# More of the first FFN inside a sequential recurrence on eight Trainium2 cores

## The chip, the cores and the metric

The kernel runs as one program on the 8 cores of one Trainium2 chip. Each core computes one of the 8 batch entries; nothing is exchanged between them. The metric is the device time of the slowest core, in microseconds (us). Each core has a tensor engine (PE; its weight loads are listed as PEld), a vector engine (DVE), a scalar engine (ACT), GpSimd (POOL) and SyncE (SP), which issues the transfers here.

## The reference, cut to what matters

For one batch entry (S = 256 steps, D = 512 channels), the first part is a recurrence of 128 partitions x 4 channels, advanced once per token by a four-stage Runge-Kutta step; its state after step t is token t of the input of an FFN:

```python
def _derivative(q, p, drive, coupling, bias):
    i_couple = jnp.tanh(q) @ coupling.T
    dq = q - q ** 3 / 3.0 - p + drive + i_couple + bias
    dp = EPSILON * (q + ALPHA - BETA * p)
    return (dq, dp)
...
up_gate = jnp.einsum('bsd,hd->bsh', x, W1)      # x: the 256 states, H = 2048
up_lin = jnp.einsum('bsd,hd->bsh', x, W3)
hidden = jax.nn.silu(up_gate) * up_lin
hidden = fwht(hidden)                            # Walsh-Hadamard transform over 2048
out = jnp.einsum('bsh,dh->bsd', hidden, W2)
```

The FFN's output is added to x. An attention over the channels and a mixture of 8 experts follow; the change doesn't touch them.

## The kernel before, in words

`oscillator` is the recurrence, `ffn` the rest of the first FFN, then come `attention` and `experts`. Each ends before the next begins.

**A step of the recurrence.** Stages s = 0 to 3 of step t hand the state through PSUM (`osc_state`). In each stage ACT computes tanh (L295) and square (L298) in two halves (h = 0, 1); DVE forms the small difference of the tanh from a reference value, `delta` (L419); PE multiplies it by the 16-bit coupling, 16 products of 48 columns (L178), and adds the correction `phi` (L183) for each half, which DVE's `change` (L428) has prepared. PE waits for `phi_ready`, ACT for `state_ready`. The large part of the coupling, for the next step's reference tanh `Th`, is `couple_main` (L211): 32 products of 64 columns, in three portions, behind stages 0, 1 and 2 (`MAIN = (0, 8, 20, 32)`: 8, 12, 12). Products on zeros (`warm_up`, L218) fill PE behind stage 0 (256 columns) and behind stage 3 (384 + 256).

**The end of stage 3 on DVE** (`last_stage`): `ND` = main sums + drive of the next step (L537), M (L539), then, after a wait for ND, `late` (L541), then, after a wait for late, the seed (L544), which DVE writes to PSUM. The next stage's difference (L419) is queued behind it.

**POOL's loop** for step t: it waits for `q_ready` (both halves of DVE's clip, L444), R = q x factors (L579), `cube[:, 0]` (L582, raises `now_ready`), R += W (L584, raises `r_ready`), the state's two 16-bit parts into X (L586, L587), `before` (L589) in stage 3, `line` (L591), `base` (L594), and the two operations of W (L569, L570). DVE's `second_stage` (stage 1) waits for `now_ready` before its first phi, for `r_ready` before its first operation on R (L432), and has its second phi behind that.

**Spare work.** `spare(t, s)` puts at most one wide operation of DVE (128 columns per partition) behind the row operations of stages 1 and 2. It is the low part of the up weights (L398, stage 2 of steps 2 to 129), one of the 256 butterflies of the Hadamard transform folded into the down weights (L385, `RD`, stage 1 from step 4, from step 130 also stage 2), or an operation of the early FFN. From step 130 on, the FFN's 16 blocks of 128 hidden channels, for tokens 0 to 127, are projected on PE behind stage 3 (four products of 128 columns a step), one block in 7 steps (`GATE_EVERY = 7`). The result after the small Hadamard transform (`mix0`) is kept.

**The FFN behind the recurrence** (`ffn`) runs over 16 blocks. For each one PE projects tokens 128 to 255 (24 products of 128 columns, L647), transforms them (L656, L657), and multiplies both token halves by the down weights (6 products of 512 columns, L664); ACT and DVE split that block of the down weights into two 16-bit parts (L698, L731). Two residual additions (L751) end it. POOL prepares the attention's weights meanwhile (`prepare`).

**Transfers.** SP issues coupling, condition, bias, identities, drive, then the weights, in that order (`prefetch`). Coupling and drive have buffers of their own (`coupS`, `Dr`).

Of the kernel before, what the change touches and what calls it, by code (L numbers as in the profile page):

```python
# [6 lines left out]
ALU = mybir.AluOpType  # L7
# [5 lines left out]
P = 128  # L13
B, S, D = 8, 256, 512
DC = D // P
H = 2048
# [34 lines left out]
MAIN = (0, 8, 20, 32)  # L51
# [3 lines left out]
GROUPS = 32  # L55
COLS = D // GROUPS
# [3 lines left out]
GATE_FIRST, GATE_EVERY = 130, 7  # L60
# [17 lines left out]
def oscillator(nc, drive, cond, bias, coup, ident, X, prefetch, RD, in_down, stage, in_up, WU, wu_lo, had, mix0):  # L78
    with ExitStack() as ctx:
# [8 lines left out]
        warm = ctx.enter_context(nc.psum_tensor("osc_warm", [P, 512], F32))  # L88
# [30 lines left out]
        setup_act, setup_dve, setup_nd, setup_pe = sem("setup_act"), sem("setup_dve"), sem("setup_nd"), sem("setup_pe")  # L119
# [3 lines left out]
        main_ready = sem("main_ready")  # L123
# [6 lines left out]
        gu_done, gate_tanh, hf_ready, hid_hi, hid_ready = (sem("gu_done"), sem("gate_tanh"), sem("hf_ready"),  # L130
# [21 lines left out]
        def gate_at(t):  # L152

            n = t - GATE_FIRST
            return divmod(n, GATE_EVERY) if 0 <= n < GATE_EVERY * (HC + 1) else (None, None)

        half = [slice(0, 2), slice(2, 4)]
        block = ctx.enter_context(nc.Block())

        @block.sync  # L160
        def _(sp):
            sp.dma_start(coupS[:], coup).then_inc(in_coup, 16)
# [4 lines left out]
            sp.dma_start(Dr[:], drive).then_inc(in_drive, 16)  # L167
# [3 lines left out]
        def _(pe):  # L171
# [34 lines left out]
            def couple_main(t, first, last):  # L206

                tiles = [(wp, k, m) for wp in (1, 0) for k in range(DC) for m in range(DC)]
                for n in range(first, last):
# [3 lines left out]
                                    stop=(n == len(tiles) - 1), skip_group_check=True)  # L213
                if last == len(tiles):
                    ins.then_inc(main_ready, 1)

            def warm_up(columns):
                return pe.matmul(warm[:, 0:columns], zero[:, 0:P], zero[:, 0:columns], start=True, stop=True)  # L218

            def project_early(hc, n):  # L220

                which, third = n // 3, n % 3
                products = [(wp, xp, k) for wp, xp in ((0, 0), (1, 0), (0, 1)) for k in range(DC)]
                for n in range(DC * third, DC * third + DC):
                    wp, xp, k = products[n]
                    last = pe.matmul(gu_ps[:, which * EARLY:(which + 1) * EARLY], WU[:, hc, which, wp, k * P:(k + 1) * P],
                                     X[:, xp, k, 0:EARLY], start=(n == 0), stop=(n == 3 * DC - 1), skip_group_check=True)
                if which and third == 2:
                    last.then_inc(gu_done, 1)

            def transform_early(hc):
                pe.wait_ge(hid_ready, hc + 1)
                pe.matmul(had_ps[:, 0:EARLY], HAD[:], hid[:, 0, :], start=True, stop=False)
                pe.matmul(had_ps[:, 0:EARLY], HAD[:], hid[:, 1, :], start=False, stop=True).then_inc(had_done, 1)
# [12 lines left out]
            for t in range(S):  # L247
                hc, at = gate_at(t)
                for s in range(STAGES):
                    couple(t, s)  # L250
                    if s == 0:
                        warm_up(256)
# [4 lines left out]
                    elif s < 3:  # L257
                        warm_up(384)
                    elif t < LAST:
                        filled = False  # L260
                        if hc is not None and hc < HC and at < 6:
                            if hc == 0 and at == 0:
                                pe.wait_ge(x_ready, EARLY)
                            if at == 0:
                                pe.wait_ge(wu_lo, 8 * (hc + 1))
                            project_early(hc, at)
                            filled = True
# [1089 lines left out]
```

## Time and profile before

| | us |
|---|---|
| median of 3 runs (lowest, highest) | 1314.87 (1309.78, 1318.65) |
| the profiled execution, its own time | 1315.94 |
| its span on the slowest core (core 5) | 1314.2 |
| its spans on the other cores | 1291.7 to 1311.2 |

A span reaches from the first to the last instruction of a core. Times in the rows are counted from the start of the span of core 5. In a timeline row the first number is the start, the second the time taken, and "x12" means that 12 instructions are merged.

### The profile page before, as it was taken

The page shows a single profiled execution, that of the slowest core. Times are in us where ns is not written, and L with a number is a line of the kernel's source. Part 1 is how long each engine was busy: PE and PEld are TensorE (multiplying, and loading weights), DVE is VectorE, ACT ScalarE, POOL GpSimd, SP SyncE. Part 2 cuts the span into 40 slices and gives each one's busy share as a digit, 9 for nine tenths or more (in the row PEclk, how much of TensorE's full clock was granted, in tenths as well). Part 3 has the DMA queues.
Part 4 walks back from the last instruction along what each step waited for, and adds up shares of the span by engine and source line. Part 5 has one row for each costly group of instructions (what it writes and reads, how often), then busy time and mean ns, then how long its engine had stood idle before and what let it go on. Part 6 is the DMA issues. An engine that isn't in the chain of part 4 may idle for free. (4 is left out here: it accounts for less than half of the span.)

```text
span 1314.2 us, 81327 instructions; the slowest of 8 cores (1291.7 to 1314.2 us)
## 1 busy us (share of the span) xinstructions
PE 1246.0 (95%) x30053; PEld 1049.0 (80%) x30053; DVE 1194.7 (91%) x12180; ACT 574.6 (44%) x4566; POOL 547.9 (42%) x2618
## 2 busy tenths in 40 slices
PE   8999999999999989999999999999999988699898
PEld 6788888888888878888888888888888864456665
DVE  6999999999999989999999999999999974687775
ACT  4444444444444434444444444444444343577542
POOL 2445555555555445554455554555544440011100
PEclk9999999999999999999999999999999999765688
DMA  3310000000000020000000000000000001940000
GB/s 103 99 54 21 21 20 21 21 21 21 21 21 21 20 71 5 5 4 5 5 5 4 5 5 5 4 5 5 5 5 4 5 3 44 295 174 2 1 1 17
DMA packets 13024, 38.52 MB, mean 29 GB/s; under 512 B 3664, under 2 KB 8528, under 8 KB 11856
## 3 DMA queue, kind: packets, MB, share of 16 engines
q1 hardware_dynamic: 12624, 33.32, 8.4%
q8 instruction: 235, 3.85, 1.2%
q14 instruction: 165, 1.35, 0.3%
HBM read 30.70 MB, written 2.62 MB: 25 GB/s over the span
## 5 line engine op out<-in xcount | busy, mean ns | idle before, releaser
L178 PE MATMUL osc_state<-osc_Tl,osc_CW 128*128 128x48 f16 x16384 | 618.0, 184 | 26.4 <-issue 5.5
L178 PEld LDWEIGHTS osc_state<-osc_Tl,osc_CW 128*128 128x128 f16 x16384 | 507.9, 96 | 132.2 <-DVE osc_Tl L419 91.8
L295 ACT ACTIVATE osc_T<-osc_state 128x2 f32<-128x2 f32 x2046 | 329.4, 172 | 603.3 <-PE osc_state L183 603.3
L211 PE MATMUL osc_main<-osc_Th,osc_CW 128*128 128x64 f16 x8192 | 376.7, 192 | 3.8 <-DVE osc_CW L345 3.0
L183 PE MATMUL osc_state<-osc_phi,osc_ID 128*128 128x2 f16 x2048 | 332.2, 172 | 2.8 <-DVE osc_phi L428 1.8
L298 ACT ACTIVATE osc_square<-osc_state 128x2 f32<-128x2 f32 x2046 | 324.6, 167 | 0.0
L419 DVE TENSOR_TENSOR osc_Tl<-osc_T,osc_Th 128x2 f16<-128x2 f32 x2048 | 310.4, 157 | 8.3 <-ACT osc_T L295 7.8
L211 PEld LDWEIGHTS osc_main<-osc_Th,osc_CW 128*128 128x128 f16 x8192 | 313.6, 97 | 4.5 <-DVE osc_CW L345 3.5
L424 DVE SCALAR_TENSOR_TENSOR osc_cube<-osc_square,osc_state 128x2 f32<-128x2 f32 x1536 | 226.3, 149 | 0.0
L183 PEld LDWEIGHTS osc_state<-osc_phi,osc_ID 128*128 128x128 f16 x2048 | 195.8, 96 | 14.3 <-DVE osc_phi L428 4.0
L589 POOL TENSOR_TENSOR osc_before<-osc_cube,osc_R 128x4 f32<-128x4 f32 x256 | 59.4, 232 | 330.8 <-DVE osc_R L432 330.8
L432 DVE SCALAR_TENSOR_TENSOR osc_R<-osc_state,osc_R 128x4 f32<-128x4 f32 x1536 | 184.6, 152 | 1.0 <-issue 0.6
L428 DVE TENSOR_TENSOR osc_phi<-osc_cube 128x2 f16<-128x2 f32 x1024 | 151.4, 153 | 0.9 <-DVE osc_cube L424 0.6
L218 PE MATMUL osc_warm<-osc_zero 128*128 128x256 f16 (+2 forms) x601 | 145.8, 292 | 0.0
L183 PE MATMUL osc_state<-osc_diff,osc_ID 128*128 128x2 f16 x512 | 87.3, 171 | 0.0
L435 DVE SCALAR_TENSOR_TENSOR osc_state<-osc_cube,osc_R 128x4 f32<-128x4 f32 x512 | 83.3, 163 | 2.2
L428 DVE TENSOR_TENSOR osc_phi<-osc_cubic,osc_base 128x2 f16<-128x2 f32 x512 | 83.9, 167 | 0.0
L594 POOL TENSOR_TENSOR osc_base<-osc_cube,osc_line 128x4 f32<-128x4 f32 x255 | 51.4, 202 | 77.6 <-DVE osc_cube L424 77.6
L428 DVE TENSOR_TENSOR osc_phi<-osc_cube,osc_before 128x2 f16<-128x2 f32 x512 | 76.2, 154 | 1.0 <-issue 1.0
L455 DVE SCALAR_TENSOR_TENSOR osc_diff<-osc_q,osc_line 128x2 f16<-128x2 f32 x512 | 75.8, 148 | 0.0
L450 DVE SCALAR_TENSOR_TENSOR osc_cubic<-osc_square,osc_q 128x2 f32<-128x2 f32 x510 | 73.4, 147 | 0.1
L444 DVE TENSOR_SCALAR osc_q<-osc_state 128x2 f32<-128x2 f32 x510 | 72.5, 146 | 0.4 <-ACT osc_square L298 0.2
(174 smaller groups left out, 1958.8 us busy)
## 6 DMA issues: line engine op xcount, KB each, us to landing
stage<-w_up SPq DMA_DIRECT2D x16, 512.0 KB, 4.2
RU<-moe_up SPq DMA_DIRECT2D x4, 2048.0 KB, 23.1
RD<-moe_down SPq DMA_DIRECT2D x1, 4096.0 KB, 42.7
RD<-w_down SPq DMA_DIRECT2D x1, 3584.0 KB, 15.8
qk<-qkv_qkp SPq DMA_DIRECT2D x16, 128.0 KB, 2.4
osc_coupS<-coup SPq DMA_DIRECT2D x1, 1024.0 KB, 5.9
wst<-w_qkv SPq DMA_DIRECT2D x1, 768.0 KB, 8.6
osc_Dr<-drive SPq DMA_DIRECT2D x1, 512.0 KB, 6.8
```

What stands on the lines that cost most here:

```text
L178: return pe.matmul(state[:, 2 * par + m // 2, o:o + WARM], CW[:, 0, k, m * P:(m + 1) * P], Tl[:, par, k:k + 1].to_broadcast([P, WARM]), st ...
L183: return pe.matmul(bank_half(par, h), ID[:], changes[:, half[h]], start=False, stop=False, skip_group_check=True)
L211: ins = pe.matmul(main_ps[:, m * LANE:m * LANE + 64], CW[:, wp, k, m * P:(m + 1) * P], Th[:, t % 2, k:k + 1].to_broadcast([P, 64]), start= ...
L218: return pe.matmul(warm[:, 0:columns], zero[:, 0:P], zero[:, 0:columns], start=True, stop=True)
L295: act.activation(T[:, 1 + t % 2 if s == 0 else 0, half[h]], source(h), ACT.Tanh, scale=unit).then_inc(tanh_ready, 1)
L298: act.activation(square[:, half[h]], source(h), ACT.Square, scale=(FINE * unit ** 3 / 3) ** 0.5).then_inc(square_ready, 1)
L419: dve.tensor_tensor(Tl[:, s % 2, half[h]], T[:, 1 + t % 2 if s == 0 else 0, half[h]], Th[:, t % 2, half[h]], ALU.subtract).then_inc(delta_ ...
L424: return dve.scalar_tensor_tensor(cube[:, s % 2, half[h]], square[:, half[h]], -linear * UNIT[s - 1], bank_half(1 - s % 2, h), ALU.add, AL ...
L428: dve.tensor_tensor(phi[:, half[h]], now[:, half[h]], then[:, half[h]], ALU.subtract).then_inc(phi_ready, 1)
L432: return dve.scalar_tensor_tensor(halves(out), bank(1 - s % 2), factor * UNIT[s - 1], halves(row), ALU.mult, ALU.add)
L435: dve.scalar_tensor_tensor(bank(1 - s % 2), halves(now), -IDW, halves(rest), ALU.mult, ALU.add).then_inc(seed_ready, 1)
L455: dve.scalar_tensor_tensor(diff[:, half[h]], now_q[:, half[h]], -(DIFF + FINE) * UNIT[3], line[:, half[h]], ALU.mult, ALU.add).then_inc(di ...
```

## The change

- The down weights' split (ACT `split_down_high`, DVE `split_down_low`) moves into the recurrence, steps 132 to 196; the FFN's own split is gone. All butterflies must be done by then, so DVE does two a step from step 4: `spare` is now also called in stage 0, between `part` (L478) and the seed of stage 0.
- The early FFN takes 4 steps for a block (`GATE_EVERY = 4`), with products behind stage 0 and stage 3, in place of the zero products. The down product of tokens 0 to 127 follows, from step 138, block by block (6 products of 256 columns each), into `acc0`. From step 203 tokens 128 to 191 are projected and transformed too, 3 steps for a block, with 64 columns.
- `ffn` is left with 64 tokens (192 to 255) and with the down product of tokens 128 to 255.
- `couple_main` is portioned 6, 14, 12, and two small products of the drive (16-bit parts `DrS`, prepared before step 0) are added behind the last portion. `late` reads the sums directly; ND becomes a copy behind the seed, for POOL alone (`nd_ready`).
- POOL's loop begins on `phi_ready` of stage 0 (both halves) instead of `q_ready`.
- Coupling and drive are loaded into parts of `RD`, in rows of 512 and 256 bytes. The first transfer of the down weights has 8 groups of columns instead of 4.

```diff
-MAIN = (0, 8, 20, 32)
+MAIN = (0, 6, 20, 32)
...
-GATE_FIRST, GATE_EVERY = 130, 7
+GATE_FIRST, GATE_EVERY = 130, 4
+LATER = 192
+LATER_FIRST, LATER_EVERY = 203, 3
+SPLIT_FIRST = 133
+DOWN_FIRST = 138
...
-        Dr = sb("Dr", [P, S, DC])
-        coupS = sb("coupS", [P, DC * D])
+        DrS = sb("DrS", [P, 2, S, DC], F16)
+        coupS = RD[:, :, D - P:D]
+        Dr = RD[:, :, D - P - S * DC // HC:D - P].rearrange("p a (t k) -> p a t k", k=DC)
...
                 if last == len(tiles):
+                    if t == 1:
+                        pe.wait_ge(drive_split, 2)
+                    if t:
+                        for part in range(2):
+                            ins = pe.matmul(main_sums, ID[:], DrS[:, part, t], start=False, stop=(part == 1),
+                                            skip_group_check=True)
                     ins.then_inc(main_ready, 1)
...
+            def fill_first(t):
+                n, at = gate_at(t)
+                c, phase = divmod(t - DOWN_FIRST, GATE_EVERY)
+                if 0 <= c < HC and phase == 0:
+                    down_early(c, 0, 2)
+                elif n is not None and n < HC and at:
+                    project_early(n, 8 * at - 4, 8 * at)
+                elif n is not None and n >= HC and at == 1:
+                    project_early(n, 8, 16)
+                else:
+                    warm_up(256, t)
...
+            act.wait_ge(setup_act, 4)
+            act.activation(DrS[:, 0].rearrange("p (a t) k -> p a t k", a=HC), Dr, ACT.Copy, scale=-1 / IDW).then_inc(drive_split, 1)
...
+            dve.scalar_tensor_tensor(DrS[:, 1].rearrange("p (a t) k -> p a t k", a=HC), Dr, -1 / IDW,
+                                     DrS[:, 0].rearrange("p (a t) k -> p a t k", a=HC), ALU.mult, ALU.subtract).then_inc(drive_split, 1)
...
-                elif (s == 1 or t >= GATE_FIRST) and t >= 4 and own.level < BUTTERFLY * GROUPS:
+                elif s < 2 and t >= 4 and own.level < BUTTERFLY * GROUPS:
                     butterfly()
...
                 n = own.mark(dve.scalar_tensor_tensor(part[:], now_q, (KEEP[0] - PULL[0] + CS) * UNIT[3], W[:, 0],
                                                       ALU.mult, ALU.add))
+                spare(t, 0)
                 own.wait(n)
                 seed(0, cubic[:], part[:])
...
-                n_nd = own.mark(dve.tensor_tensor(ND[:], main_sums, Dr[:, t + 1], ALU.add))
+                n = own.mark(dve.scalar_tensor_tensor(late[:], cube[:, 1], -IDW, main_sums, ALU.mult, ALU.add))
                 own.wait(n_m)
                 dve.tensor_scalar(M[:], Mu[:], CS * (SHIFT + CLAMP), CS * (SHIFT - CLAMP), ALU.min, ALU.max).then_inc(m_ready, 1)
-                own.wait(n_nd)
-                n = own.mark(dve.scalar_tensor_tensor(late[:], cube[:, 1], -IDW, ND[:], ALU.mult, ALU.add))
                 own.wait(n)
                 dve.wait_ge(m_ready, t + 2)
                 dve.tensor_tensor(bank(0), halves(late[:]), halves(M[:]), ALU.add).then_inc(seed_ready, 1)
+                dve.tensor_copy(ND[:], main_sums).then_inc(nd_ready, 1)
...
-                pool.wait_ge(q_ready, t + 1)
+                pool.wait_ge(phi_ready, 2 * STAGES * t + 2)
                 n = own.mark(pool.tensor_tensor(row, q[:, t % 2].unsqueeze(1).to_broadcast([P, 6, DC]), of_q[:], ALU.mult))
...
-    N = S - EARLY
+    N = S - LATER
...
-                for tt, hidden in enumerate((mix0[:, c], mix[:, c % 2])):
-                    for n, (hp, wp) in enumerate(((0, 0), (0, 1), (1, 0))):
-                        last = pe.matmul(acc_ps[tt][:, :], hidden[:, hp, :], WD[:, c, wp, :],
-                                         start=(c == 0 and n == 0), stop=(c == HC - 1 and n == 2), skip_group_check=True)
+                for n, (hp, wp) in enumerate(((0, 0), (0, 1), (1, 0))):
+                    last = pe.matmul(acc1[:, :], mixL[:, c, hp, :], WD[:, c, wp, :],
+                                     start=(c == 0 and n == 0), stop=(c == HC - 1 and n == 2), skip_group_check=True)
...
-            def down_high(c):
-                act.activation(WD[:, c, 0], RD[:, c], ACT.Copy, scale=WS).then_inc(down_hi, 1)
...
-            def down_low(c):
-                dve.wait_ge(down_hi, c + 1)
-                dve.scalar_tensor_tensor(WD[:, c, 1], RD[:, c], WS, WD[:, c, 0], ALU.mult, ALU.subtract).then_inc(down_lo, 1)
```

## Rows read from the trace of the kernel before

**Rows 1.** Stages: stretch, length, busy us (instructions) of engines, granted clock, DMA share, GB/s.

```profile
13.30:1052.30 1039.00, 1008.30 (x28100) 890.46 (x28098) 1004.94 (x11713) 432.53 (x4273) 518.14 (x2556) 1.00 0.06 17
1052.30:1103.10 50.80, 45.00 (x512) 32.57 (x512) 32.31 (x82) 19.62 (x65) 15.77 (x10) 1.00 0.01 3
1103.10:1314.20 211.10, 183.55 (x1384) 121.91 (x1384) 153.97 (x366) 116.00 (x219) 13.80 (x48) 0.71 0.26 83
```

**Rows 2.** Timeline of ACT, one step: start, duration, engine, line, operation, names, shapes.

```profile
1011.28 0.17 ACT L295 ACTIVATE osc_T<-osc_state 128x2 f32<-128x2 f32 x1 [0.55 <-PE osc_state L183]
...
1012.49 0.17 ACT L295 ACTIVATE osc_T<-osc_state 128x2 f32<-128x2 f32 x1 [0.82 <-PE osc_state L183]
```

**Rows 3.** Timeline of PE in the FFN behind the recurrence, one block.

```profile
1090.19 0.83 PE L647 MATMUL ffn_gate<-X,WU 128*128 128x128 f16 x12
...
1091.64 0.81 PE L664 MATMUL ffn_acc<-ffn_WD,mix 128*128 128x512 f16 x3
...
1092.94 0.83 PE L647 MATMUL ffn_gate<-X,WU 128*128 128x128 f16 x12
```

**Rows 4.** Timeline of PE in the same step as rows 2.

```profile
1012.56 0.41 PE L211 MATMUL osc_main<-osc_Th,osc_CW 128*128 128x64 f16 x8
...
1013.38 0.53 PE L211 MATMUL osc_main<-osc_Th,osc_CW 128*128 128x64 f16 x12
1013.83 0.35 PE L178 MATMUL osc_state<-osc_Tl,osc_CW 128*128 128x48 f16 x7
```

**Rows 5.** Timeline of DVE in the FFN behind the recurrence.

```profile
1063.05 3.18 DVE L727 TENSOR_TENSOR ffn_hid<-ffn_hf,ffn_hid 128x128 f16<-128x128 f32 x1
...
1101.76 1.29 DVE L751 SCALAR_TENSOR_TENSOR x<-ffn_acc,xres 128x512 f32<-128x512 f32 x2 [2.00 <-PE ffn_acc L664]
```

**Rows 6.** Timeline of ACT before the first step.

```profile
10.47 2.71 ACT L285 ACTIVATE osc_Dr<-osc_Dr,osc_biasM 128x256 f32<-128x256 f32 x4 [1.52 <-DMA osc_Dr<-drive]
```

**Rows 7.** Timeline of DVE before the first step.

```profile
8.59 2.29 DVE L345 SCALAR_TENSOR_TENSOR osc_CW<-osc_coupS,osc_CW 128x2048 f16<-128x2048 f32 x1 [0.65 <-ACT osc_CW L277]
```

**Rows 8.** Timeline of DVE in the same step as rows 2.

```profile
1011.26 0.16 DVE L541 SCALAR_TENSOR_TENSOR osc_late<-osc_cube,osc_ND 128x4 f32<-128x4 f32 x1
1011.45 0.17 DVE L544 TENSOR_TENSOR osc_state<-osc_late,osc_M 128x4 f32<-128x4 f32 x1
1011.54 0.15 DVE L419 TENSOR_TENSOR osc_Tl<-osc_T,osc_Th 128x2 f16<-128x2 f32 x1
...
1012.03 0.19 DVE L428 TENSOR_TENSOR osc_phi<-osc_cubic,osc_base 128x2 f16<-128x2 f32 x1
...
1012.21 0.15 DVE L428 TENSOR_TENSOR osc_phi<-osc_cubic,osc_base 128x2 f16<-128x2 f32 x1
...
1013.06 0.15 DVE L432 SCALAR_TENSOR_TENSOR osc_R<-osc_state,osc_R 128x4 f32<-128x4 f32 x1
1013.13 0.15 DVE L428 TENSOR_TENSOR osc_phi<-osc_cube 128x2 f16<-128x2 f32 x1
```

**Rows 9.** Timeline of POOL in the same step as rows 2.

```profile
1011.97 0.23 POOL L579 TENSOR_TENSOR osc_R<-osc_q,osc_of_q 128x24 f32<-128x24 f32 x1
1012.28 0.22 POOL L582 TENSOR_TENSOR osc_cube<-osc_cubic,osc_R 128x4 f32<-128x4 f32 x1
1012.45 0.21 POOL L584 TENSOR_TENSOR osc_R<-osc_R,osc_W 128x12 f32<-128x12 f32 x1
```

**Rows 10.** Timeline of DVE in a step with two wide operations.

```profile
256.43 0.28 DVE L385 TENSOR_TENSOR RD<-osc_level 128x128 f32<-128x128 f32 x1
256.63 0.16 DVE L435 SCALAR_TENSOR_TENSOR osc_state<-osc_cube,osc_R 128x4 f32<-128x4 f32 x1
...
257.36 0.28 DVE L398 SCALAR_TENSOR_TENSOR WU<-stage,WU 128x128 f16<-128x128 f32 x1
```

**Rows 11.** Timeline of POOL in the same step as rows 10.

```profile
257.45 0.24 POOL L589 TENSOR_TENSOR osc_before<-osc_cube,osc_R 128x4 f32<-128x4 f32 x1 [1.25 <-DVE osc_R L432]
```

**Rows 12.** L589 in 20 late steps: duration in ns min/median/max, first and last start.

```profile
L589 POOL TENSOR_TENSOR osc_before<-osc_cube,osc_R x20: 198/198/246, 962.1 to 1038.6; 128x4 f32<-128x4 f32 x20
```

More of the change, by code:

```diff
@@ L55 @@
 GROUPS = 32
+FIRST_GROUPS = 8
 COLS = D // GROUPS
@@ L75, in wait, with oscillator @@
         self.eng.wait_ge(self.sem, n)
[L78 removed]
+def oscillator(nc, drive, cond, bias, coup, ident, X, prefetch, RD, in_down, stage, in_up, WU, wu_lo, had, mix0, mixL, WD, acc0):
     with ExitStack() as ctx:
@@ L220, in project_early @@
[L220 to L229, printed above, removed]
@@ new lines, in couple_main, with warm_up, project_early @@
+                    ins.then_inc(main_ready, 1)
+            def warm_up(columns, t=0):
+                return pe.matmul(acc0[:, 0:columns], zero[:, 0:P], zero[:, 0:columns], start=(t <= DOWN_FIRST),
+                                 stop=True, skip_group_check=True)
+            def project_early(n, first, last):
+                w = tokens(n)
+                products = [(which, wp, xp, k) for which in range(2) for wp, xp in ((0, 0), (1, 0), (0, 1)) for k in range(DC)]
+                for i in range(first, last):
+                    which, wp, xp, k = products[i]
+                    ins = pe.matmul(gu_ps[:, which * w:(which + 1) * w], WU[:, n % HC, which, wp, k * P:(k + 1) * P],
+                                    X[:, xp, k, 0:EARLY] if n < HC else X[:, xp, k, EARLY:LATER],
+                                    start=(i % (3 * DC) == 0), stop=(i % (3 * DC) == 3 * DC - 1), skip_group_check=True)
+                if last == len(products):
+                    ins.then_inc(gu_done, 1)
@@ new lines, in transform_early, with down_early @@
+            def transform_early(n):
+                w = tokens(n)
+                pe.wait_ge(hid_ready, n + 1)
+                pe.matmul(had_ps[:, 0:w], HAD[:], hid[:, 0, 0:w], start=True, stop=False)
+                pe.matmul(had_ps[:, 0:w], HAD[:], hid[:, 1, 0:w], start=False, stop=True).then_inc(had_done, 1)
+            def down_early(c, first, last):
+                products = [(cols, hp, wp) for cols in range(2) for hp, wp in ((0, 0), (0, 1), (1, 0))]
+                if first == 0:
+                    pe.wait_ge(wd_lo, 4 * (c + 1))
+                    pe.wait_ge(mix_ok, c + 1)
+                for i in range(first, last):
+                    cols, hp, wp = products[i]
+                    pe.matmul(acc0[:, cols * 256:cols * 256 + 256], mix0[:, c, hp, :], WD[:, c, wp, cols * 256:cols * 256 + 256],
+                              start=(c == 0 and i == 0), stop=(c == HC - 1 and i == 5), skip_group_check=True)
@@ new lines, in gate, with hidden @@
+            def gate(n):
+                w = tokens(n)
+                dve.wait_ge(gate_tanh_done, n + 1)
+                own.gated = own.mark(dve.scalar_tensor_tensor(gated[:, 0:w], thS[:, 0:w], 1.0, gu_ps[:, 0:w], ALU.add, ALU.mult))
+            def hidden(n):
+                w = tokens(n)
+                own.wait(own.gated)
+                dve.scalar_tensor_tensor(hf[:, 0:w], gated[:, 0:w], 0.5 / (WS * WS), gu_ps[:, w:2 * w],
+                                         ALU.mult, ALU.mult).then_inc(hf_ready, 1)
```

263 lines of the change are left out of this document (159 added, 104 removed).

## The prediction

> **What bounds the kernel now.** I read the page first, then the table by stage on the slowest core, from which every number below is [rows 1]: the recurrence takes 1039.0 us of 1314.2, the first FFN behind it 50.8 us, everything later 211.1 us at a mean granted clock of 0.71. The change touches only the first two and what precedes them.
>
> The timeline of one undisturbed step near the end of the recurrence, where no spare work is done, shows that no engine is full for long: four stages follow each other as a loop of ScalarE tanh, VectorE difference, 11 products, correction, tanh. The first tanh of stage 0 starts at 1011.28, that of stage 1 at 1012.49, which is 1.21 us [rows 2], out of a mean of 1039.0 / 256 = 4.06 for a step [rows 1]. Work beside that loop is free only where it fits. So for each edit I ask whether it lies in the loop.
>
> **The FFN behind the recurrence.** One of its 16 blocks takes 2.75 us of TensorE, from 1090.19 to 1092.94: six 512-column products of 0.216 us (1091.64 to 1092.94), and 26 of 128 columns [rows 3]. The change leaves 64 tokens and one of two token halves of the down product. A 64-column product costs 0.030 us: twelve of them take 0.12 more than eight [rows 4]. A block becomes 24 x 0.030 + 0.06 + 3 x 0.216 = 1.43 us, 16 of them 22.9 against 44.0. Of the 50.8 us, 44.0 are these products, 1.29 the two residuals at the end [rows 5]; 5.5 are the start and stalls. They do not go away with the down split: `hidden_low` (L727), which remains, once took 3.18 us [rows 5], and POOL's ten preparing operations fill 15.8 us of the stage [rows 1]. I keep 5.5 (bounds 3 and 8). New time: 22.9 + 5.5 + 0.7 = 29.1, a gain of **21.7 us** (19 to 24). DVE's four operations of 64 tokens and ScalarE's three are shorter than the 1.43 us block, so TensorE stays the bound.
>
> **Before the first step.** The drive must now be scaled on ScalarE (2.71 us in four operations, as before [rows 6]), then split into two 16-bit parts: 1024 elements on ScalarE, then 1024 on VectorE. The coupling's low part, 2048 elements, took 2.29 on VectorE [rows 7], so each is about 1.15, both ahead of the first seed: **+2.4 us** with the copy's waits. Coupling and drive now land in 512- and 256-byte pieces; I allow up to 2 more.
>
> **Stage 0 gains.** Before, `late` started at 1011.26 because it waited for `ND`, the seed at 1011.45, the first difference at 1011.54 [rows 8]. Now `late` reads the sums directly, in ND's place, so one wait of about 0.1 in front of the seed goes: it moves to about 1011.34 (an estimate from these rows). The difference is then set by its tanh, 1011.28 + 0.17 + 0.03 = 1011.48. Through the second half 0.04 of these 0.06 us survive. Then the first phi, at 1012.03, lasted 0.19, where the second lasted 0.15: POOL's L579 had begun 0.06 before it [rows 8, 9]. POOL now waits for phi instead of q, so that collision goes: another 0.04. Sum: stage 0 is 0.08 shorter, and its last phi starts at 1012.13 instead of 1012.21. The two drive products (0.03 each) lie in stage 2 behind 12 main products with 0.08 of room, shown by the gap of stage 1 (12 products from 1013.38, next tile at 1013.83 [rows 4]).
>
> **Stage 1 gives it back.** POOL's wait moved past phi. Behind it are queued, in order, L579, L582 (now_ready) and L584 (r_ready); VectorE's stage 1 waits for both. Before, L579 started at 1011.97 and L584 ended at 1012.66, while VectorE asked for it at 1013.06: 0.40 of slack [rows 8, 9]. Now L579 starts at 1012.13 + 0.15 + 0.08 (a wake-up allowance; L582 starts 0.08 after L579's end [rows 9]) = 1012.36, L584 ends 0.69 later at 1013.05, and VectorE, which would ask at 1012.98, gets it at 1013.08. The second phi is queued right behind: 1013.15, against 1013.13 before. The two halves of stage 2 follow it, so a step without spare work is again **as long as before**. The gain of stage 0 is used up. Fourteen main products instead of 12 in stage 1 take 0.43 us and still just fit.
>
> **Spare work.** A wide operation (128 columns) in stage 1 pushes the seed by 0.20 and was hidden: 256.43, then the seed at 256.63 [rows 10]. With the row operations 0.02 to 0.10 later, the same operation pushes stage 2's first difference about 0.02 beyond its tanh: +0.02 in 64 steps of the down split, 1.3 us; the 64-token ones are short and cost nothing.
> In 128 steps (4 to 131) there is now a second butterfly, in stage 0 behind `part`. In VectorE's own order it fits: the seed goes from `part` + 0.19 to + 0.27, still ahead of the tanh of stage 1. But it starts 0.01 us ahead of L579, now at the head of the critical POOL chain. What such an overlap costs POOL is in the trace: L589 took 0.24 us where VectorE's wide L398 began 0.09 ahead of it, and has a median of 0.198 where nearly no step has one [rows 10 to 12]. So at least 0.05; if POOL is let in at the same point of the wide operation, starting 0.08 earlier costs 0.13. The row is the nearest thing, the offset argues for more; I take 0.09. Each such step: 0.02 + 0.09 = 0.11, times 128 = **+14.1 us** (9 to 19). The early down products (four of 256 columns, half of 0.216 each, 0.43 us) equal stage 3's window, projections (0.22) and transform are below it: nothing.
>
> **Sum.** -21.7 + 2.4 + 14.1 + 1.3 = -3.9. The profiled execution took 1315.94 (span 1314.2), the median of three runs is 1314.87; so 1311. With 0.05 in place of 0.09 it is 1306, with 0.13 it is 1316.
>
> **A rule on that overlap.** The trace shows a POOL operation lengthened by 0.05 us under a two-input VectorE operation [rows 10 to 12]. The Trainium skill, SBUF — State Buffer, Who interferes with whom, says that a VectorE instruction with two SBUF inputs and a GpSimd one that reads SBUF exclude each other, the later one blocking until the first finishes. By that rule the trace agrees that there is a collision, but L589 waited 0.05 and not the 0.19 that were left of the wide operation.
>
> **Rivals.**
> - *No collision.* L579 or the butterfly is shifted enough to miss the other. Then the 128 steps cost nothing: 1314.9 - 21.7 + 2.4 = 1296. For it: the two start 0.01 apart, and small shifts decide; against it: a 0.28 operation beside one of 0.23 nearly always overlaps.
> - *The POOL chain does not bind.* If r_ready comes 0.1 earlier than my addition, 0.08 stays in each of 255 steps: 20.4 more, 1275. For it: only 0.10 decides. Against it: all its terms are rows.
> - *The whole wide operation is waited for.* L579 loses 0.27 instead of 0.09, a step 0.29: 37 us in 128 steps, 1334. It makes the kernel slower from a wait of 0.12 on. For it: the 3.18 us [rows 5]; against it: [rows 11, 12]. This is what the rule above would do if it held to the letter.
> - *POOL is first.* The butterfly waits for L579 (0.23), seed and stage 1 follow 0.18 beyond the old time: about 1321.
>
> **How the numbers follow.** Forecast (1306 to 1316) 0.44; no collision 0.18; POOL chain not binding 0.13; whole wait 0.12; POOL first 0.08; the rest, a start or stalls much dearer, 0.05. The range, 1273 to 1323, leaves out the whole wait and part of the rest. About 1% (13 us) is what a measurement of this kernel can tell from no change. Faster by more: 0.18 + 0.13 + 0.04 from good luck in the FFN's stalls = 0.35. Slower by more: 0.12 + 0.01 = 0.13. Within: 0.52.
>
> **What would show it.** The FFN stage at 27 to 32 us; first tanh of step 0 at 15 to 17 us; tanh to tanh of stage 0 at 1.13 instead of 1.21, and the second stage-1 phi of VectorE starting right after the operation that waits for L584, with idle before it named POOL osc_R; in steps 4 to 131 L579 at 0.27 to 0.36 us and a step 0.07 to 0.15 us longer than one after step 250. If VectorE never idles for POOL, or L579 stays at 0.23, the sum is wrong, and the time is one of the lower two.

## The result: 1348.4 us, slower than before

| | before | after |
|---|---|---|
| median of runs on the same chip (lowest, highest) | 1312.32 (1309.52, 1318.65), 4 runs | 1348.35 (1346.62, 1349.27), 4 runs |
| ratio, 95% interval | 1 | 1.0266 [1.0223, 1.0309] |
| the profiled execution, its own time | 1315.94 | 1348.66 |
| its span on the slowest core | 1314.2 (core 5) | 1346.9 (core 2) |

The forecast was 1311 with a range of 1273 to 1323. It was wrong: the kernel is 36 us slower. Executions of every kernel here come in a fast and a slower state; ratios compare the fast ones alone and medians take all, so the two need not agree exactly, and e2 below has too few fast ones for a ratio.

The table by stage of the changed kernel answers to [rows 1]; the columns are the same.

```profile
15.50:1113.90 1098.40, 1045.85 (x29044) 924.97 (x29042) 1039.34 (x11842) 452.49 (x4385) 535.81 (x2555) 1.00 0.06 17
1113.90:1141.50 27.60, 23.35 (x464) 16.95 (x464) 16.69 (x66) 8.58 (x49) 14.22 (x10) 1.00 0.02 5
1141.50:1346.80 205.30, 182.34 (x1384) 124.10 (x1384) 153.30 (x366) 116.85 (x219) 13.88 (x48) 0.70 0.27 85
```

The FFN fell from 50.8 to 27.6 us (forecast 29.1). The first tanh comes 2.2 us later (15.5 against 13.3); the first seed, of which the forecast's +2.4 spoke, comes 3.4 later, and the 1.1 between the two lies in step 0. But the recurrence grew from 1039.0 to 1098.4: +59.4, where the forecast had +15.4. With -5.8 in the untouched rest, on another core, that is -23.2 + 2.2 + 59.4 - 5.8 = 32.6, the difference of the two spans (32.7). So nearly all that went wrong lies inside the recurrence.

Cut at the starts of each stage's first tanh, the median step looks as follows. Rows further down are the experiments. "Late" is steps 205 to 247, without butterflies in stage 0; "early" is steps 60 to 129, with them.

| us | stage 0 | 1 | 2 | 3 | late step | early step |
|---|---|---|---|---|---|---|
| before | 1.204 | 0.921 | 0.926 | 0.933 | 3.985 | 3.986 |
| after | 1.260 | 1.037 | 0.927 | 0.932 | 4.155 | 4.291 |
| e1: POOL on q again | 1.295 | 0.921 | 0.927 | 0.933 | 4.077 | 4.083 |
| e2: old `late` chain again | 1.164 | 1.033 | 0.927 | 0.933 | 4.057 | 4.196 |
| e3: both | 1.205 | 0.923 | 0.927 | 0.933 | 3.988 | 3.994 |
| e9: kernel before, POOL on phi | 1.166 | 1.034 | 0.927 | 0.933 | 4.060 | 4.061 |

The three excesses are 0.056 in stage 0 and 0.116 in stage 1 of every step, 0.17 x 255 = 43 us, and 0.136 more in each of 128 early steps, 17 us. Together 61, about the 59.4 of the recurrence. The excess of the early steps lies in stage 1 (1.162 instead of 1.037) and, with 0.010, in stage 2.

### The profile page after: what moved, and what is told of

Same layout as the page of the kernel before. It is cut to its first block and busy times, and to the rows that moved or that the text cites. A ratio compares the mean times of both kernels' runs of the same rounds, so it can differ in the third digit from the quotient of the medians.

```text
span 1346.9 us, 83580 instructions; the slowest of 8 cores (1321.0 to 1346.9 us)
## 1 busy us (share of the span) xinstructions
PE 1261.5 (94%) x30947; PEld 1070.6 (79%) x30947; DVE 1212.8 (90%) x12293; ACT 585.3 (43%) x4663; POOL 564.3 (42%) x2618
## 5 line engine op out<-in xcount | busy, mean ns | idle before, releaser
L204 PE MATMUL osc_state<-osc_Tl,osc_CW 128*128 128x48 f16 x16384 | 647.4, 184 | 47.4 <-DVE osc_Tl L555 12.4
L204 PEld LDWEIGHTS osc_state<-osc_Tl,osc_CW 128*128 128x128 f16 x16384 | 518.4, 96 | 139.8 <-DVE osc_Tl L555 126.8
L555 DVE TENSOR_TENSOR osc_Tl<-osc_T,osc_Th 128x2 f16<-128x2 f32 x2048 | 306.6, 154 | 6.7 <-ACT osc_T L365 5.9
L568 DVE SCALAR_TENSOR_TENSOR osc_R<-osc_state,osc_R 128x4 f32<-128x4 f32 x1536 | 185.4, 152 | 1.1 <-issue 0.4
L564 DVE TENSOR_TENSOR osc_phi<-osc_cube 128x2 f16<-128x2 f32 x1024 | 158.4, 158 | 14.0 <-POOL osc_cube L718 0.5
L715 POOL TENSOR_TENSOR osc_R<-osc_q,osc_of_q 128x24 f32<-128x24 f32 x256 | 78.1, 305 | 119.8 <-DVE osc_phi L564 119.8
L250 PE MATMUL acc<-osc_zero 128*128 128x256 f16 (+2 forms) x521 | 125.6, 298 | 0.0
L707 POOL TENSOR_TENSOR osc_W<-osc_W,osc_ND 128x12 f32<-128x12 f32 x256 | 53.7, 210 | 64.4 <-DVE osc_ND L680 60.0
L679 DVE TENSOR_TENSOR osc_state<-osc_late,osc_M 128x4 f32<-128x4 f32 x255 | 54.5, 214 | 27.3 <-DVE osc_M L676 1.1
L586 DVE SCALAR_TENSOR_TENSOR osc_cubic<-osc_square,osc_q 128x2 f32<-128x2 f32 x510 | 78.9, 158 | 0.1
L564 DVE TENSOR_TENSOR osc_phi<-osc_cube,osc_before 128x2 f16<-128x2 f32 x512 | 76.0, 154 | 1.1 <-issue 1.1
```

What stands on the lines that cost most here:

```text
L204: return pe.matmul(state[:, 2 * par + m // 2, o:o + WARM], CW[:, 0, k, m * P:(m + 1) * P], Tl[:, par, k:k + 1].to_broadcast([P, WARM]), st ...
L250: return pe.matmul(acc0[:, 0:columns], zero[:, 0:P], zero[:, 0:columns], start=(t <= DOWN_FIRST), stop=True, skip_group_check=True)
L555: dve.tensor_tensor(Tl[:, s % 2, half[h]], T[:, 1 + t % 2 if s == 0 else 0, half[h]], Th[:, t % 2, half[h]], ALU.subtract).then_inc(delta_ ...
L564: dve.tensor_tensor(phi[:, half[h]], now[:, half[h]], then[:, half[h]], ALU.subtract).then_inc(phi_ready, 1)
L568: return dve.scalar_tensor_tensor(halves(out), bank(1 - s % 2), factor * UNIT[s - 1], halves(row), ALU.mult, ALU.add)
L586: ins = dve.scalar_tensor_tensor(cubic[:, half[h]], square[:, half[h]], SMAX, now_q[:, half[h]], ALU.min, ALU.mult)
```

## What the profile after shows

**Stage 0.** ScalarE's timeline of one late step of the changed kernel, the answer to [rows 2], gives the two tanh starts, 1.27 apart.

```profile
1096.52 0.17 ACT L365 ACTIVATE osc_T<-osc_state 128x2 f32<-128x2 f32 x1 [0.54 <-PE osc_state L209]
...
1097.79 0.17 ACT L365 ACTIVATE osc_T<-osc_state 128x2 f32<-128x2 f32 x1 [0.76 <-PE osc_state L209]
```

VectorE's timeline of the same step answers to [rows 8]. L674 is now `late`, L676 M, L679 the seed, L680 the copy ND, L555 the difference, L586 the cubic term that phi needs, L564 phi and L568 the row operation.

```profile
1096.31 0.15 DVE L674 SCALAR_TENSOR_TENSOR osc_late<-osc_cube,osc_main 128x4 f32<-128x4 f32 x1
1096.38 0.17 DVE L676 TENSOR_SCALAR osc_M<-osc_Mu 128x4 f32<-128x4 f32 x1
1096.66 0.21 DVE L679 TENSOR_TENSOR osc_state<-osc_late,osc_M 128x4 f32<-128x4 f32 x1
1096.79 0.15 DVE L680 COPY osc_ND<-osc_main 128x4 f32<-128x4 f32 x1
1096.86 0.14 DVE L555 TENSOR_TENSOR osc_Tl<-osc_T,osc_Th 128x2 f16<-128x2 f32 x1
...
1097.13 0.17 DVE L586 SCALAR_TENSOR_TENSOR osc_cubic<-osc_square,osc_q 128x2 f32<-128x2 f32 x1
...
1097.37 0.15 DVE L564 TENSOR_TENSOR osc_phi<-osc_cubic,osc_base 128x2 f16<-128x2 f32 x1
...
1097.51 0.15 DVE L564 TENSOR_TENSOR osc_phi<-osc_cubic,osc_base 128x2 f16<-128x2 f32 x1
...
1098.35 0.21 DVE L564 TENSOR_TENSOR osc_phi<-osc_cube 128x2 f16<-128x2 f32 x1
1098.48 0.15 DVE L568 SCALAR_TENSOR_TENSOR osc_R<-osc_state,osc_R 128x4 f32<-128x4 f32 x1
1098.55 0.14 DVE L564 TENSOR_TENSOR osc_phi<-osc_cube 128x2 f16<-128x2 f32 x1
```

POOL's timeline of the same step answers to [rows 9]: L705 and L707 are the two operations of W, L715 is the old L579, L718 raises `now_ready`, L720 `r_ready`.

```profile
1096.63 0.22 POOL L705 TENSOR_TENSOR osc_W<-osc_M,osc_of_m 128x16 f32<-128x16 f32 x1
1097.08 0.21 POOL L707 TENSOR_TENSOR osc_W<-osc_W,osc_ND 128x12 f32<-128x12 f32 x1 [0.23 <-DVE osc_ND L680]
1097.74 0.23 POOL L715 TENSOR_TENSOR osc_R<-osc_q,osc_of_q 128x24 f32<-128x24 f32 x1 [0.45 <-DVE osc_phi L564]
1098.04 0.20 POOL L718 TENSOR_TENSOR osc_cube<-osc_cubic,osc_R 128x4 f32<-128x4 f32 x1
1098.19 0.21 POOL L720 TENSOR_TENSOR osc_R<-osc_R,osc_W 128x12 f32<-128x12 f32 x1
```

From tanh to difference it takes 1096.86 - 1096.52 = 0.34, where it was 0.26 [rows 2, 8] and was to become 0.20. `late` is early, as forecast. The seed starts 0.14 after the tanh, which is earlier than before (0.17 [rows 2, 8]) but not by as much as forecast, since it waits until 0.11 after M's end (1096.55). It takes 0.21 instead of 0.17 beside POOL's L705, so the operation behind it starts 0.13 after it and not 0.09, and that operation is the copy, which takes another 0.07 ahead of the difference. The copy's late place costs once more: POOL's L707 waits for it and begins 0.05 ahead of the cubic term, which takes 0.17; before, L570 began 0.14 ahead of it and it took 0.14. Phi no longer meets L715: both take 0.15, where the first took 0.19 [rows 8]. By the medians of steps 205 to 247 the difference is 0.075 later, the cubic term adds 0.02 and phi gives back 0.04: together the 0.056 of the stage.

**Stage 1.** L715 starts 0.08 after the last phi's end, as forecast. VectorE's first phi of stage 1, which needs `now_ready`, starts 0.11 after L718's end (1098.24), and everything is queued behind it. Before the change it was this row, 0.49 behind its tanh at 1012.49:

```profile
1012.98 0.16 DVE L428 TENSOR_TENSOR osc_phi<-osc_cube 128x2 f16<-128x2 f32 x1
```

Now it starts 0.56 behind its tanh and takes 0.21, so its end is 0.12 later, and that is what the stage grew by. Why it takes 0.21 is not shown; in the early steps it takes 0.16.

**Butterfly steps.** VectorE's and POOL's timelines of an early step, and of a late one (604 us) whose wide operation reads one of its two operands from PSUM (`osc_gu`):

```profile
454.91 0.28 DVE L485 TENSOR_TENSOR osc_level<-RD 128x128 f32<-128x128 f32 x1
...
603.84 0.28 DVE L509 SCALAR_TENSOR_TENSOR osc_hf<-osc_gated,osc_gu 128x128 f32<-128x128 f32 x1
```

```profile
454.92 0.39 POOL L715 TENSOR_TENSOR osc_R<-osc_q,osc_of_q 128x24 f32<-128x24 f32 x1 [0.44 <-DVE osc_phi L564]
...
603.85 0.23 POOL L715 TENSOR_TENSOR osc_R<-osc_q,osc_of_q 128x24 f32<-128x24 f32 x1 [0.60 <-DVE osc_phi L564]
```

The durations of L715 (ns, minimum/median/maximum) over the early and then the later steps:

```profile
L715 POOL TENSOR_TENSOR osc_R<-osc_q,osc_of_q x122: 228/383/389, 30.5 to 560.7; 128x24 f32<-128x24 f32 x122
...
L715 POOL TENSOR_TENSOR osc_R<-osc_q,osc_of_q x127: 227/227/384, 582.2 to 1110.2; 128x24 f32<-128x24 f32 x127
```

The minimum of the first row is a step ahead of the butterflies. In the 128 steps with a butterfly in stage 0, that begins 0.01 before L715 and costs POOL 0.156 us (127 of them between 382 and 389 ns). All 16 operations of the second kind, at the same offset and as long, cost it nothing. That theirs is a SCALAR_TENSOR_TENSOR is not the reason, as L398 is one too and lengthened L589 [rows 10 to 12].

**The rest.** TensorE's timeline in the FFN, the answer to [rows 3]: a block takes 1.40 us (1128.60 to 1130.01), forecast 1.43.

```profile
1128.60 0.81 PE L793 MATMUL ffn_acc<-WD,mixL 128*128 128x512 f16 x3
...
1130.01 0.81 PE L793 MATMUL ffn_acc<-WD,mixL 128*128 128x512 f16 x3
```

Before the first step, the drive's two parts take 1.06 on ScalarE and 1.23 on VectorE, each forecast as 1.15. The scaling ahead of them begins 1.17 later than in [rows 6]:

```profile
11.64 2.68 ACT L353 ACTIVATE RD<-RD,osc_biasM 128x256 f32<-128x256 f32 x4 [1.43 <-DMA RD<-drive]
14.35 1.06 ACT L356 ACTIVATE osc_DrS<-RD 128x1024 f16<-128x1024 f32 x1
```

```profile
15.52 1.23 DVE L460 SCALAR_TENSOR_TENSOR osc_DrS<-RD,osc_DrS 128x1024 f16<-128x1024 f32 x1 [2.64 <-ACT osc_DrS L356]
...
17.12 0.17 DVE L470 TENSOR_TENSOR osc_state<-osc_late,osc_M 128x4 f32<-128x4 f32 x1
```

The last row is the first seed; in the kernel before it was this one, 3.37 earlier. The first tanh (15.52) does not wait for VectorE's part.

```profile
13.75 0.17 DVE L370 TENSOR_TENSOR osc_state<-osc_late,osc_M 128x4 f32<-128x4 f32 x1
```

## Experiments: undoing the two moves

The theory (A): two edits, each meant to shorten stage 0, cost the time, and TensorE's new work costs nothing. The rival (B): TensorE or the butterflies' slot cost it by themselves.

**e1: POOL waits for q again.**

```diff
-                pool.wait_ge(phi_ready, 2 * STAGES * t + 2)
+                pool.wait_ge(q_ready, t + 1)
```

> The changed kernel with one thing undone: POOL's loop begins on q_ready again, as before the change. In the changed kernel stage 0 takes 1.26 us, stage 1 1.16 (steps 4 to 131, with a butterfly in stage 0) or 1.04 (later). Theory A, the moved POOL wait binds stage 1 (VectorE waits for now_ready and r_ready): stage 1 falls to 0.93 in all steps, stage 0 stays near 1.26 or gets 0.04 longer, as its phi meets POOL's L579 operation again; the time falls by 30 to 38 us to 1310 to 1318. Theory B, the second butterfly's own room in VectorE's order is the cost: steps 4 to 131 stay 0.1 or more longer than the later ones, and the time is above 1330. Theory C, TensorE is bound by the 14 main products and the fills: stage 1 stays above 1.0.

1313.52 us, ratio to before 1.0018 [0.9994, 1.0042]. Stage 1 is back at 0.921, and an early step costs 0.006 more than a late one instead of 0.136. But stage 0 is 1.295, 0.09 above the kernel before. The butterfly of stage 0 now meets L720, which begins 0.02 behind it and takes 0.327 where it takes 0.207 in the late steps; that chain has slack here, and it costs the step next to nothing.

```profile
L720 POOL TENSOR_TENSOR osc_R<-osc_R,osc_W x128: 207/327/332, 30.4 to 559.8; 128x12 f32<-128x12 f32 x128
```

**e2: the old chain.** ND first, `late` from ND, no copy behind the seed; POOL still on phi.

```diff
-                n = own.mark(dve.scalar_tensor_tensor(late[:], cube[:, 1], -IDW, main_sums, ALU.mult, ALU.add))
+                dve.tensor_copy(ND[:], main_sums).then_inc(nd_ready, 1)
...
+                dve.wait_ge(nd_ready, t + 2)
+                n = own.mark(dve.scalar_tensor_tensor(late[:], cube[:, 1], -IDW, ND[:], ALU.mult, ALU.add))
...
-                dve.tensor_copy(ND[:], main_sums).then_inc(nd_ready, 1)
```

> The changed kernel with one thing undone: at the end of stage 3 VectorE copies the sums to ND first, and late is computed from ND with the old wait, then the seed; no copy stands behind the seed. POOL still begins on phi. Theory A, the new order (seed behind M, then the copy of ND, then the difference) costs in stage 0 what it was to save: stage 0 falls from 1.26 to about 1.20, stage 1 stays 1.04 and 1.16, the time falls by 0.055 x 255 = 14 us to 1334. Theory B, the order helps and stage 0 is long for another cause: stage 0 grows to 1.30 or more, and the time goes to 1358 or above.

1329.09 us (1325.28 to 1331.31; the kernel before 1313.92). Stage 0 is 1.164, not the expected 1.20. So the forecast saving of 0.04 by the missing phi collision was real, and it had been hidden in the changed kernel by the chain, which costs 1.260 - 1.164 = 0.096.

**e3: both undone.**

> Both undone: POOL begins on q_ready, and late comes from ND as before; the rest of the change stays (FFN work inside, two butterflies a step, drive through TensorE, 6, 14, 12 main products). If the two together are the whole loss, a step without spare work is 3.99 us again in all stretches, and the time is that of before less the FFN's 23 us plus 2.2 at the start: 1289 to 1297. If TensorE's fills or the butterfly in stage 0 cost by themselves, it is above 1300, and steps 4 to 131 are longer than the later ones.

1292.64 us, ratio 0.9808 [0.9722, 0.9893]. All else of the change is in it: 14 main products, early down products, two butterflies a step. Its late step is 3.988 against 3.985, its early one 3.994 against 3.986. The steps 138 to 201, which hold the early down products, are 3.99 too. That is A; B is out. The change without its two moves is a gain of about 21 us.

**e4: half of the butterflies.** Only the 128 of stage 1 are made; the output lacks the other half of the transform.

```diff
-                elif s < 2 and t >= 4 and own.level < BUTTERFLY * GROUPS:
+                elif s == 1 and t >= 4 and own.level < BUTTERFLY * GROUPS // 2:
```

> The changed kernel without the butterflies of stage 0: only half of the 256 are done, in stage 1 of steps 4 to 131, the other half is left out (the down weights are then not wholly transformed). Theory A, the overlap of that butterfly with POOL's L715 lengthens the POOL chain: steps 4 to 131 fall from 4.29 to 4.155 to 4.18 us, as the later ones, and the time by 14 to 17 us to 1331 to 1334; L715 takes 0.23 instead of 0.38. Theory B, these steps are longer for another cause (the up split in stage 2, transfers): no change of more than 3 us.

1332.94 us, ratio 1.0129 [1.0041, 1.0217]: 15.4 us less than the changed kernel, and an early step is 4.150, like a late one. L715 in the early steps, which had a median of 383:

```profile
L715 POOL TENSOR_TENSOR osc_R<-osc_q,osc_of_q x125: 225/227/228, 30.5 to 557.2; 128x24 f32<-128x24 f32 x125
```

**e9: the wait alone, in the kernel before.** The inverse edit of e1, made in the kernel before.

> The kernel before with POOL's one wait moved from q_ready to phi_ready and nothing else of the change. Theory A (the late wait costs what the run with the late chain undone showed: stage 0 from 1.204 to 1.164 by the missing collision of the first phi, stage 1 from 0.92 to 1.03 by the wait for r_ready and now_ready, the rest as before): a step of 4.06 instead of 3.985 us, 255 x 0.075 = 19 us, so 1329 to 1334. Theory B (the move costs only beside the new TensorE work and the second butterfly): within 0.5% of the kernel before.

1330.42 us, ratio 1.0123 [1.0101, 1.0145]. ScalarE's timeline of one of its steps shows stage 0 at 1.16; stage 1 is 1.034 (table above), as in the changed kernel.

```profile
1053.99 0.17 ACT L295 ACTIVATE osc_T<-osc_state 128x2 f32<-128x2 f32 x1 [0.55 <-PE osc_state L183]
...
1055.15 0.17 ACT L295 ACTIVATE osc_T<-osc_state 128x2 f32<-128x2 f32 x1 [0.78 <-PE osc_state L183]
```

The forecast said of this edit: -0.04 in stage 0, and in stage 1 what the wait costs. Measured: -0.038 and +0.113, that is +0.075 a step, 19 us.

## Experiments: why the new chain is slow, and what repairs it

All of e5, e6, e7 and e10 are the changed kernel with e1's edit or a variation of it.

**e5: the order of two waits.** The seed needs `late` and M. `late` is done first, M last.

```diff
-                own.wait(n)
                 dve.wait_ge(m_ready, t + 2)
+                own.wait(n)
                 dve.tensor_tensor(bank(0), halves(late[:]), halves(M[:]), ALU.add).then_inc(seed_ready, 1)
```

> POOL on q_ready as in e1 (1.296 us in stage 0, 4.08 a step), and one thing more: the seed of stage 0 waits first for M, then for late, instead of the other way round. In the changed kernel the seed starts 0.106 after M's end, where it started 0.035 after late's end before the change. Theory A, the second of two waits on one instruction costs 0.07 us more when it is the last to be fulfilled: the seed starts 0.035 after M, gets ahead of POOL's first W operation, lasts 0.17 instead of 0.21, and the difference is 0.12 earlier; stage 0 falls to 1.17 to 1.20, the time by 25 to 30 us. Theory B, the seed is held by the POOL operation it overlaps: seed and stage 0 stay as in e1, within 0.01.

1288.43 us, ratio 0.9837 [0.9815, 0.9858]. Against e1 this is 25 us from two exchanged lines. Its VectorE and ScalarE timelines:

```profile
1035.21 0.17 DVE L676 TENSOR_SCALAR osc_M<-osc_Mu 128x4 f32<-128x4 f32 x1
1035.42 0.17 DVE L679 TENSOR_TENSOR osc_state<-osc_late,osc_M 128x4 f32<-128x4 f32 x1
1035.50 0.15 DVE L680 COPY osc_ND<-osc_main 128x4 f32<-128x4 f32 x1
1035.57 0.15 DVE L555 TENSOR_TENSOR osc_Tl<-osc_T,osc_Th 128x2 f16<-128x2 f32 x1
```

```profile
1035.36 0.17 ACT L365 ACTIVATE osc_T<-osc_state 128x2 f32<-128x2 f32 x1 [0.55 <-PE osc_state L209]
```

The seed starts 0.04 after M's end (1035.38) instead of 0.11, ahead of POOL's L705 (1035.47), so it takes 0.17, and the difference starts 0.21 after its tanh. Stage 0 is 1.183.

The trace also shows why the order counts. Of the two waits in front of the seed, the one written first is part of the seed's own record; the one written second is a record of its own ahead of it, of 0.021 us, on VectorE's sequencer (DVEq in the rows), not on the engine itself. In the changed kernel that is the wait for M (L678), in e5 the one for VectorE's own counter (L80):

```profile
L678 DVEq EVENT_SEMAPHORE  x126: 21/21/21, 585.3 to 1109.1; - x126
```

```profile
L80 DVEq EVENT_SEMAPHORE  x1: 21/21/21, 1035.3 to 1035.3; - x1
```

By the medians of steps 205 to 247 the record of L678 begins 0.038 after M's end and the seed 0.066 after that record's start, together 0.104. In e5 the record stands 0.05 ahead of M's end, as `late` is long done, and the seed, which now waits for M itself, starts 0.034 after M's end.

**e6: the copy ahead of the seed**, with the old order of waits.

```diff
+                dve.tensor_copy(ND[:], main_sums).then_inc(nd_ready, 1)
                 own.wait(n)
                 dve.wait_ge(m_ready, t + 2)
                 dve.tensor_tensor(bank(0), halves(late[:]), halves(M[:]), ALU.add).then_inc(seed_ready, 1)
-                dve.tensor_copy(ND[:], main_sums).then_inc(nd_ready, 1)
```

> POOL on q_ready as in e1, and the copy of ND stands between M and the seed, where VectorE idles, instead of behind the seed. Theory A, the copy behind the seed costs its 0.07 us in front of the difference: stage 0 falls from 1.296 to 1.22 to 1.23, the time by 17 to 19 us against e1. Theory B, only the seed's own end matters for the difference: stage 0 stays near 1.29.

1292.63 us, ratio 0.9875 [0.9814, 0.9936]. Stage 0 is 1.205; 1.22 to 1.23 was expected, so the copy's place was worth somewhat more than thought: 0.09 against e1. The difference is 0.07 earlier, and the other 0.02 is the cubic term (0.144 instead of 0.167), ahead of which L707 no longer begins so closely. The seed still starts 0.104 after M's end, behind the record of the second wait.

**e10: both**, with POOL on q.

> The changed kernel with POOL on q_ready again, the seed's waits in the order M, late, and ND's copy ahead of the seed: both repairs together, without the wait on the first phi alone. If the order of the waits is what counts and the copy has its place in the seed's waiting time, stage 0 is 1.16 to 1.19 (the tanh then sets the difference, 0.99 into the step) and the time 1283 to 1288. If each repair only undoes the other, 1288 to 1293 and stage 0 at 1.20.

1285.78 us, ratio 0.9787 [0.9770, 0.9805]; stage 0 is 1.179, step 3.959. The two repairs overlap: after e5 the difference is set by its tanh, so the copy's place adds only 0.004.

**e7: as e10, with POOL on the first phi of stage 0 alone** (`2 * STAGES * t + 1`).

> Wait order of e5 and place of the copy of e6 together, and POOL begins on the first phi of stage 0 (phi_ready 8t + 1): behind the operation it used to disturb, 0.14 us ahead of where the change put it. If all three causes are as said, stage 0 is 1.12 to 1.14, stage 1 stays 0.93, a step takes 3.91 to 3.93, and the time is 1270 to 1282, below both kernels. If half a phi is still too late for stage 1, stage 1 is 0.95 to 1.0 and the time 1280 to 1295.

1285.03 us (1279.78 to 1291.67), ratio 0.9795 [0.9738, 0.9852]. The late step met its expectation, the time missed its by 3 us. The late step is 3.924, 0.035 less than in e10, since stage 0 is 1.140; over 255 steps that would be 9 us, and the medians differ by less than 1. The early steps gain less: stage 1 is 0.948 in them, the case of the second half of the expectation, and a step is 3.949 against 3.967. In the two traces the median core's recurrence is 4.4 us shorter than in e10 (1026.9 against 1031.3), all of it in the steps from 132 on; and the slowest core spends 209.4 us behind the FFN against 205.8, in work that neither kernel changes. What holds up the steps before 132 wasn't settled. VectorE's timeline (first fence) and POOL's (second) show that a collision remains, with the roles exchanged: `part` (L614) starts 0.05 after L715 and takes 0.20 instead of 0.15, while L715 keeps its 0.23.

```profile
1030.85 0.20 DVE L614 SCALAR_TENSOR_TENSOR osc_part<-osc_q,osc_W 128x4 f32<-128x4 f32 x1
```

```profile
1030.80 0.23 POOL L715 TENSOR_TENSOR osc_R<-osc_q,osc_of_q 128x24 f32<-128x24 f32 x1 [0.34 <-DVE osc_phi L564]
```

**e8: the changed kernel, with `now_ready` waited for ahead of VectorE's own counter in stage 1.**

```diff
-                own.wait(n[0])
                 dve.wait_ge(now_ready, t + 1)
+                own.wait(n[0])
```

> The changed kernel, POOL on phi as in it, with the two waits in front of stage 1's first phi swapped: POOL's now_ready first, VectorE's own cube second. Theory A, the second wait costs 0.07 us when it is the last: that phi starts 0.035 after POOL's operation instead of 0.104, and as r_ready comes later anyway, stage 1 falls by 0.03 to 0.07 (from 1.16 and 1.04), the time by 8 to 16 us. Theory B, no such cost: nothing changes.

1343.13 us, ratio 1.0233 [1.0207, 1.0259]: 5 us better than the changed kernel, not 8 to 16. In the late steps stage 1 fell from 1.037 to 0.970, but stage 2 rose from 0.927 to 0.956. In the early ones stage 1 fell from 1.162 to 1.091 and stage 2 rose by as much, from 0.937 to 1.007: there the exchange gained nothing. What comes to bind is the wait for `r_ready`, right behind, on which the second half depends: the row operation (L568) starts 0.03 after L720's end. In a late step the first phi still starts 0.08 after L718's end (1091.47):

```profile
1091.55 0.16 DVE L564 TENSOR_TENSOR osc_phi<-osc_cube 128x2 f16<-128x2 f32 x1
1091.66 0.16 DVE L568 SCALAR_TENSOR_TENSOR osc_R<-osc_state,osc_R 128x4 f32<-128x4 f32 x1
```

```profile
1091.27 0.20 POOL L718 TENSOR_TENSOR osc_cube<-osc_cubic,osc_R 128x4 f32<-128x4 f32 x1
1091.42 0.21 POOL L720 TENSOR_TENSOR osc_R<-osc_R,osc_W 128x12 f32<-128x12 f32 x1
```

In an early step it starts 0.03 after it (457.59), the whole 0.07 sooner:

```profile
457.62 0.16 DVE L564 TENSOR_TENSOR osc_phi<-osc_cube 128x2 f16<-128x2 f32 x1
```

```profile
457.37 0.22 POOL L718 TENSOR_TENSOR osc_cube<-osc_cubic,osc_R 128x4 f32<-128x4 f32 x1
```

The record of the second wait explains both. In the late steps VectorE issues its second cube just before L718 ends, the record follows 0.047 after that cube's start, which is 0.019 after L718's end, and the phi comes 0.066 after it; in the early steps the record stands 0.10 before L718's end.

## Why the prediction was wrong, by its steps

- **The FFN behind the recurrence: right.** 23.2 us gained, forecast 21.7. The block was 0.03 shorter, and start, stalls and residual came to 27.6 - 16 x 1.40 = 5.2 instead of 6.2.
- **Before the first step: too small.** The forecast was for the first seed: +3.4 came for +2.4. The split took 1.06 + 1.23, as forecast. The other 1.2 is the later start of the scaling, behind a later landing of coupling and drive; the forecast had allowed up to 2 for it and put nothing into the sum. That the smaller pieces cause it was not tested. Over the eight cores the median of the first seed moved from 13.1 to 16.4.
- **Stage 0 gains: the step that failed most.** Forecast -0.08, measured +0.056. The error of 0.136 x 255 = 35 us is nearly the whole miss of 37. Its phi part was right (-0.038 in e9). Its other part was not. "It moves to about 1011.34" put the seed 0.11 earlier, 0.06 behind the tanh, since `late` starts earlier. But M now ends last, and the seed came 0.11 after M (1096.55 to 1096.66), where before it came 0.03 after `late`. That the wait for M costs 0.07 more in second place is what e5 shows; there the seed is 0.06 behind the tanh, where the forecast had it. The seed, 0.07 too late, then meets POOL's L705 (+0.04), and the copy, which the forecast had given no time, delays the difference (+0.07) and the cubic term (+0.02; e6). The forecast looked for what bound `late` and stopped there: it didn't ask which of the seed's two operands would be last. With both put right the first part is worth 0.025 (e10: 1.179) of the 0.04 forecast, and with POOL off phi as well (e7) stage 0 is 0.064 shorter, near the 0.08.
- **Stage 1 gives it back: right in kind, too small in size.** POOL's chain binds. Stage 1 rose by 0.116 (0.113 in e9) instead of 0.08. The chain to L718 came as forecast; what binds first is `now_ready`, which VectorE follows 0.11 later, where `r_ready` had been given 0.03. The forecast's own rows gave more than 0.08, too: from the last phi of stage 0 to the second phi of stage 1 they have 1013.15 - 1012.13 = 1.02 against 0.92 before, so a step longer by 0.02, which "as long as before" put at nothing; that is 5 us. Measured are 1098.55 - 1097.51 = 1.04. The stages together: -0.08 + 0.08 was forecast, +0.056 + 0.116 came.
- **Fourteen main products, drive products, early down products: right.** e3 bounds them together at 0.003 a step in the late steps and 0.004 in steps 132 to 204. TensorE's row below shows the four early down products behind stage 3 of one step, and the next tile's products 0.56 later.

```profile
853.55 0.60 PE L279 MATMUL acc<-WD,mix 128*128 128x256 f16 x4
854.11 0.57 PE L204 MATMUL osc_state<-osc_Tl,osc_CW 128*128 128x48 f16 x16
```

- **Spare work: right in kind, a size off.** Forecast 0.11 a step, measured 0.136, that is 17.4 for 14.1 us (15.4 by e4). L715 lost 0.156 instead of 0.09, and the first phi of stage 1 starts 0.17 later than in the late steps; that the step grew by 0.136 only is owed to that phi taking 0.16 there instead of 0.21, which the forecast did not have. The 0.02 in 64 steps of the down split did not come: steps 132 to 204 have the median of the late ones, 4.155. The upper bound for L715's loss, 0.13, "let in at the same point", was the nearer: L589 began 0.09 into the wide operation and lost 0.05 [rows 11, 12], L715 begins 0.01 into it and loses 0.156, and in e1 L720 begins 0.02 into it and loses 0.12. All three are let in 0.14 to 0.17 us after the wide operation's start, out of its 0.28.
- **Rivals.** "No collision" and "POOL is first" are excluded by L715's 383 ns, "the POOL chain does not bind" by e1, "the whole wide operation is waited for" by 0.156 against 0.27. The forecast had no rival for a difference that comes later than before, and that is the case that came. The range was too narrow for that reason: it had a price on POOL's waits from both sides, and none on VectorE's own new wait.

**The rule on that overlap.** L715 is held up for about half of a wide operation's recorded 0.28 us and not for all of it, so the block until the first has finished, by which the forecast read the rule, is not what was measured. The record need not be the time for which an operation holds what the two share: VectorE itself starts its next operation 0.20 after the wide one's start [rows 10]. Which it is, no run here shows. On who is held up the trace agrees. The Trainium skill, SBUF — State Buffer, Who interferes with whom, says that issue order decides who blocks, and that a VectorE instruction with at most one SBUF input, outside the 2-port perf modes, leaves GpSimd alone. By the rows: the later one was lengthened (L715 behind the butterfly, the seed behind L705, the cubic term behind L707, `part` behind L715 in e7; the first phi of stage 1, 0.15 behind L720, in the late steps only), and the 16 operations with one operand in PSUM left L715 at 227 ns.

## What to carry to other kernels

When an edit makes one operand of an instruction earlier, look for the operand that is last now, and put the wait for that one first, so that the wait that becomes a record of its own is one already met; here the order of two waits was worth 25 us of 1313. Moving an engine's wait off a small collision (0.04) is only a gain if the chain behind that wait has the slack, counted to the start of the waiting instruction on the other engine and not to the end of the last one on this. The large part of this change, the FFN's work in TensorE's spare windows, was sound: with POOL's old wait and the seed's chain put right (e10) the kernel takes 1285.8 us, 2.1% less than before.

## What the runs showed of the hardware beyond that

- An instruction of VectorE with two waits started 0.03 to 0.04 us after the last of its producers ended when the wait for it stood first, and 0.10 to 0.11 after when it stood second (e5 against the changed kernel). The second wait is a record of its own, and the instruction starts 0.066 us after that record's start. With POOL as the producer the numbers are the same, 0.033 against 0.104 in the early steps of e8; in its late steps it is 0.085, as the record comes too late there.
- Two small operations, 128 x 4 on VectorE and 128 x 16 on POOL, disturb each other too: the seed took 0.214 us behind the start of L705 and 0.17 ahead of it, and the next operation of VectorE started later by as much.
